# A cross-network recommender kernel: three more matmul tiles as split products, their differences shared with GpSimd, gathers, wrap stores and queue order rearranged

## The chip, the cores and the metric

One core of a Trainium2 chip runs the whole kernel. The metric is the device time of one execution in microseconds (us). Before the change the median of three runs is 794.93 us (794.71 to 799.95).

## The reference, cut to what matters

There are 1024 samples and 39 embedding tables. The kernel looks up one row of 16 numbers per sample and table, `x0[b, i, d]`, and runs two layers of a compressed interaction network and a three-layer tower, all in float32:

```
x0   = stack of tbl_i[ids[:, i]]                    # 1024 x 39 x 16
cur0 = relu(sum_ij x0[b,i,d] x0[b,j,d] W0[i,j,:])   # 128 outputs per (b, d)
next_h, direct0 = split(cur0, 2)                    # 64 and 64
cur1 = relu(sum_ij x0[b,i,d] next_h[b,j,d] W1[i,j,:])
z    = sum over d of concat(direct0, cur1)          # 1024 x 192
h    = relu(concat(z, dense_ctx) @ W_top1 + b1)     # 208 -> 512
h    = relu(h @ W_top2 + b2)                        # 512 -> 256
y    = h @ W_top3
```

## The kernel before, in words

The batch is cut into 32 units of 32 samples. A unit has 512 columns (32 samples x 16 dims), and every tile is up to 128 partitions by 512 columns. The engines run programs of their own, written out by hand, and meet at semaphores.

**Gather and store.** GpSimd looks up the rows with ten indirect DMAs per unit into `emb`, four units deep (`gather`, L159). SP stores them into a DRAM scratch `x_dram`, field by field (`store_x`, L181). Layer 0 wants the fields with a wrap, so 22 rows behind the 39 fields repeat the first ones. For units 0 to 2 SP writes most of them straight from `emb` by three small stores. For later units it waits until the row store has landed and copies from DRAM to DRAM (`wrap_x`, L191).

**Layer 0.** SP loads `own`, `near` and `hop`, copies of the fields on 117 partitions (`load_pair`, L202). ScalarE copies `own` and `hop` into a PSUM tile `factor` (`move_factor`, L296), of which there are two used in turn, in the order of the list `FACTORS`. VectorE multiplies them into `z0`: 4 "near" tiles (L401) and 3 "far" ones (L407). TensorE multiplies these 7 tiles by `w0_sb` as plain float32 (L473, L476). ScalarE applies relu (`relu0`, L281). Half of the result is summed by VectorE (`sum0`, L435), the other half is stored to `h_dram` and loaded back, replicated, as `hid_rep`. Layer 0 runs two units ahead of layer 1.

**Layer 1.** A unit has 20 tiles, in four groups (t = 0 to 3) of five. For each group ScalarE copies the hidden rows into `factor`, and VectorE multiplies `feat_rep` by it. Of the 20 tiles, 9 are plain: the product goes into `zp` (L422) and TensorE multiplies it as float32 (L486), two matmul instructions a tile. The other 11 are split (`SPLIT = (2, 3, 3, 3)`): the product goes into `zs` (L415), ScalarE rounds it to the narrower matmul type as `z_hi` (L294), VectorE makes the difference `z_lo = zs - z_hi` (L430), and TensorE adds three passes: `z_hi` by `w1_hi` (L491), `z_hi` by `w1_lo` (L492) and `z_lo` by `w1_hi` (L496). ScalarE's relu follows (`relu1`, L287), and VectorE sums over the dims (`sum1`, L439).

**Order.** VectorE makes near and far of unit u+2 first and then the groups of unit u, each difference behind the next group's split product. On ScalarE the copies of factors 0 and 1 of a unit stand ahead of `relu1` of the unit before. SP's loop holds, for each u: `load_feat(u+1)`, `load_hidden(u+1)`, `load_pair(u+3)`, `store_hidden(u+2)`, `store_x(u+4)`, `wrap_x(u+4)`. Ahead of the loop SP loads the tower's weights. The tower's three steps (`mlp1` to `mlp3`) run once per four units.

Of the kernel before, what the change touches and what calls it, by code (L numbers as in the profile page):

```python
# [17 lines left out]
EB = 4  # L18
# [8 lines left out]
DIRECT_UNITS = 3  # L27
FIRST_WRAPS = [(STORED, 0, 1, S, P), (STORED + FB - 1, 1, 5, 0, P), (STORED + 5 * FB - 1, 5, 6, 0, (ROWS - STORED - 5 * FB + 1) * S)]
# [3 lines left out]
SPLIT = (2, 3, 3, 3)  # L32
PLAIN = tuple(SI - n for n in SPLIT)
SMAX, PMAX = max(SPLIT), max(PLAIN)
# [3 lines left out]
ZS_BUFS, ZP_BUFS, HI_BUFS, LO_BUFS = 2, 3, 3, 3  # L38
# [13 lines left out]
def tower(nc, table, ids, id_base, w0_ij, w0_ji, w1_split, w1_plain, dense_t, w_top1, b_top1, w_top2, b_top2,  # L52
# [8 lines left out]
    with ExitStack() as ctx:  # L61
# [30 lines left out]
        zp = [sb(f"zp{k}", [P, PMAX, U]) for k in range(ZP_BUFS)]  # L92
        zs = [sb(f"zs{k}", [P, SMAX, U]) for k in range(ZS_BUFS)]
        z_hi = [sb(f"z_hi{k}", [P, SMAX, U], f32r) for k in range(HI_BUFS)]
        z_lo = [sb(f"z_lo{k}", [P, SMAX, U], f32r) for k in range(LO_BUFS)]
# [15 lines left out]
        factor = [ps(f"factor{k}", [P, U]) for k in range(2)]  # L111
        mlp_ps = ps("mlp_ps", [P, M1, RS])
# [11 lines left out]
        x_wrapped = [sem(f"x_wrapped{k}") for k in range(2)]  # L124
# [8 lines left out]
        zp_made = sem("zp_made")  # L133
        hi_made = sem("hi_made")
        lo_made = sem("lo_made")
        cur0_done = sem("cur0_done")
        zp_used = sem("zp_used")
        hi_used = sem("hi_used")
        lo_used = sem("lo_used")
        act0_done = sem("act0_done")  # L140
# [8 lines left out]
        def stored(u):  # L149
            return 16 * sum(1 + (len(FIRST_WRAPS) if v < DIRECT_UNITS else 0) for v in range(u % EB, u + 1, EB))  # L150

        def wrapped(u):
            return 16 * sum(v >= DIRECT_UNITS for v in range(u % 2, u + 1, 2))

        block = ctx.enter_context(nc.Block())

        @block.gpsimd
        def _(pool):
            def gather(u):  # L159
                q = u % EB  # L160
                if u >= EB:
                    pool.wait_ge(x_stored[q], stored(u - EB))
                for g in range(FG):
                    nc.gpsimd.indirect_dma_start(  # L164
                        emb[q][:, g, :], None, table,
                        bass.IndirectOffsetOnAxis(ids_sb[:, u * FG + g:u * FG + g + 1], 0)).then_inc(gathered[q], 16)

            pool.wait_ge(rows_made, 1)
            for u in range(UNITS):
                gather(u)  # L170

        @block.sync
        def _(sp):
# [7 lines left out]
            def store_x(u):  # L181
                q = u % EB
                sp.wait_ge(gathered[q], 16 * FG * (u // EB + 1))
                sp.dma_start(bass.AP(x_dram.tensor, u * X_UNIT, [[DIM, P], [FB * U, FG], [1, DIM]]),
                             emb[q][:, :, :]).then_inc(x_stored[q], 16)
                if u < DIRECT_UNITS:
                    for row, g0, g1, p0, p1 in FIRST_WRAPS:
                        sp.dma_start(bass.AP(x_dram.tensor, u * X_UNIT + row * U, [[DIM, p1 - p0], [FB * U, g1 - g0], [1, DIM]]),
                                     emb[q][p0:p1, g0:g1, :]).then_inc(x_stored[q], 16)

            def wrap_x(u):  # L191
                sp.wait_ge(x_stored[u % EB], stored(u))
                sp.dma_start(bass.AP(x_dram.tensor, u * X_UNIT + STORED * U, [[U, ROWS - STORED], [1, U]]),
                             bass.AP(x_dram.tensor, u * X_UNIT + (STORED - FIELDS) * U, [[U, ROWS - STORED], [1, U]])
                             ).then_inc(x_wrapped[u % 2], 16)

            def wait_x(u):
                sp.wait_ge(x_stored[u % EB], stored(u))
                if u >= DIRECT_UNITS:
                    sp.wait_ge(x_wrapped[u % 2], wrapped(u))  # L200

            def load_pair(u):  # L202
                wait_x(u)
# [30 lines left out]

            store_x(0)
# [9 lines left out]
            sp.dma_start(wt1_sb[0:HALF, 0, :], w_top1[0:HALF, :]).then_inc(mlp_in, 16)  # L245
            sp.dma_start(wt1_sb[:, 1, :], w_top1[HALF:HALF + P, :]).then_inc(mlp_in, 16)
            sp.dma_start(wt1_sb[HALF:DIRECT_DENSE, 0, :], w_top1[HALF + P:, :]).then_inc(mlp_in, 16)
            sp.dma_start(wt2_sb[:], w_top2.rearrange("(k p) m -> p k m", p=P)).then_inc(mlp_in, 16)
            sp.dma_start(wt3_sb[:], w_top3).then_inc(mlp_in, 16)
            sp.dma_start(bt1_sb[:], b_top1).then_inc(mlp_in, 16)  # L250
            sp.dma_start(bt2_sb[:], b_top2).then_inc(mlp_in, 16)
            sp.dma_start(top0[HALF:DIRECT_DENSE, :], dense_t).then_inc(mlp_in, 16)

            for u in range(UNITS):
                if 0 < u < UNITS - 1:
                    load_feat(u + 1)
                if u + 1 < UNITS:
                    load_hidden(u + 1)
# [4 lines left out]
                if u + 4 < UNITS:  # L263
                    store_x(u + 4)
                    wrap_x(u + 4)
# [6 lines left out]
        def _(act):  # L272
# [16 lines left out]
            def round_hi(u, t):  # L289
# [4 lines left out]
                nc.scalar.activation(z_hi[n % HI_BUFS][:, 0:SPLIT[t], :], zs[n % ZS_BUFS][:, 0:SPLIT[t], :], ACT.Copy).then_inc(hi_made, 1)  # L294

            def move_factor(k):  # L296
# [7 lines left out]
                if k >= 2:  # L304
# [5 lines left out]
                    else:  # L310
                        act.wait_ge(zp_made, TJ * v + w + 1)
# [72 lines left out]
        def _(dve):  # L384
# [25 lines left out]
            def make_split(u, t):  # L410
                n, k = TJ * u + t, FACTOR_AT["hid", u, t]
                dve.wait_ge(factor_moved, k + 1)
                if n >= ZS_BUFS:
                    dve.wait_ge(lo_made, n - ZS_BUFS + 1)
                nc.vector.tensor_tensor(zs[n % ZS_BUFS][:, 0:SPLIT[t], :], feat_rep[u % 2][:, 0:SPLIT[t], :],  # L415
                                        factor[k % 2][:].unsqueeze(1).broadcast_to([P, SPLIT[t], U]), ALU.mult).then_inc(zs_made, 1)

            def make_plain(u, t):
                n, k = TJ * u + t, FACTOR_AT["hid", u, t]
                if n >= ZP_BUFS:  # L420
                    dve.wait_ge(zp_used, n - ZP_BUFS + 1)
# [24 lines left out]
            for u in range(UNITS):  # L446
                if 0 < u < UNITS - 2:
                    make_z0_near(u + 2)
                    make_z0_far(u + 2)
                dve.wait_ge(feat_in[u % 2], 16 * (u // 2 + 1))  # L450
                for t in range(TJ):
                    make_split(u, t)
                    if t:
                        make_lo(u, t - 1)
                    make_plain(u, t)
                    if u == 0 and t == 1:
                        make_z0_near(2)
                        make_z0_far(2)
                    if u and t == 2:
                        sum1(u - 1)  # L460
                if u + 2 < UNITS:
                    sum0(u + 2)
                make_lo(u, TJ - 1)
# [3 lines left out]
        def _(pe):  # L467
# [10 lines left out]

            def layer1(u):
                for t in range(TJ):  # L480
                    n = TJ * u + t
                    pe.wait_ge(zp_made, n + 1)
                    if t == 0 and u:
                        pe.wait_ge(act1_done, u)
                    for s in range(PLAIN[t]):
                        last = nc.tensor.matmul(cur1[:], w1_sb[:, P_AT[t] + s, :], zp[n % ZP_BUFS][:, s, :],  # L486
                                                start=t == 0 and s == 0, stop=False)
                    last.then_inc(zp_used, 1)
                    pe.wait_ge(hi_made, n + 1)
                    for s in range(SPLIT[t]):  # L490
                        nc.tensor.matmul(cur1[:], w1_hi[:, S_AT[t] + s, :], z_hi[n % HI_BUFS][:, s, :], start=False, stop=False)  # L491
# [3 lines left out]
                    for s in range(SPLIT[t]):  # L495
# [111 lines left out]
```

## Time and profile before

| | |
|---|---|
| median of three runs | 794.93 us |
| the profiled execution | 798.21 us |
| its span on the core | 796.3 us |
| TensorE, VectorE busy | 744.0, 720.1 us |
| ScalarE, GpSimd busy | 340.1, 394.4 us |
| mean granted TensorE clock | 0.983 |

The page and the views cover one execution, with times in microseconds from the start of the span. "Busy" is the time in which an engine ran at least one instruction. Matmuls are pipelined, so a busy TensorE may still have room. In the names, PE is TensorE, DVE is VectorE, ACT is ScalarE, POOL is GpSimd, and SPq is the queue in which SP issues DMAs.

### The profile page before, as it was taken

The numbers are of one execution on the slowest core, as the hardware profiler recorded it, in microseconds if no ns is written. First come the engines' busy times: TensorE is split into PE (matmuls) and PEld (weight loads), VectorE is DVE, ScalarE is ACT, GpSimd is POOL, SyncE is SP. The second block draws the span as 40 slices with busy tenths as digits, with TensorE's granted clock in tenths as the row PEclk, the third lists the DMA queues.
The fourth block names the chain that finished last, engine by engine and source line by source line (L and its number), as shares of the span: only waits on it lengthen the run. The fifth ranks groups of instructions, "written<-read, shape, count | busy, mean of one in ns | idle before, by whom it ended". The sixth has DMA issues, their size and how long they took to land.

```text
span 796.3 us, 7060 instructions
## 1 busy us (share of the span) xinstructions
PE 744.0 (93%) x2384; PEld 430.3 (54%) x2384; DVE 720.1 (90%) x515; ACT 340.1 (43%) x442; POOL 394.4 (50%) x324
## 2 busy tenths in 40 slices
PE   0846899999999999999999999999999999999997
PEld 0313355555655565556655566556655566556655
DVE  1128399999999999999999999999999999999993
ACT  1012254444444455444444455444544454444542
POOL 6777788765755555566565554566555400000000
PEclk9976899999999999999999999999999999999999
DMA  4486888887777778877777778877777777875500
GB/s 124 120 185 156 188 209 194 189 190 185 195 182 186 181 179 199 206 187 171 182 176 187 181 185 191 208 193 171 175 182 181 180 183 188 202 200 119 126 0 1
DMA packets 81881, 136.16 MB, mean 171 GB/s; under 512 B 52731, under 2 KB 59310, under 8 KB 69908
## 3 DMA queue, kind: packets, MB, share of 16 engines
q1 hardware_dynamic: 71300, 131.74, 67.9%
q0 software_dynamic: 10240, 2.64, 2.8%
q10 hardware_dynamic: 304, 1.31, 0.7%
q8 instruction: 19, 0.31, 0.2%
q14 instruction: 18, 0.15, 0.1%
HBM read 128.71 MB, written 8.20 MB: 172 GB/s over the span
## 4 chain that ended last, share of the span: by engine, by line
PE 78%; ACT 0%; issue 0%; DVE 0%
PE cur L486 27%; PE cur L473 11%; PE cur L496 9%; PE cur L492 9%; PE cur L491 9%; PE cur L476 8%; PE mlp_ps L518 2%; PE mlp_ps L510 2%; PE mlp_ps L525 0%; ACT act L287 0%; ACT h L322 0%; DVE top L439 0%; ACT h L327 0%; ACT low L331 0%
## 5 line engine op out<-in xcount | busy, mean ns | idle before, releaser
L164 POOL DMA_INDIRECT emb<-table,ids_sb x320 | 394.2, 1232 | 232.3 <-DMA x_dram<-emb 137.9
L486 PE MATMUL cur<-zp,w_sb 128*128 128x512 f32 x576 | 271.4, 598 | 8.4 <-DVE zp L422 8.1
L294 ACT ACTIVATE z_hi<-zs 128x1536 fp32r<-128x1536 f32 (+1 forms) x128 | 176.7, 1380 | 108.1 <-DVE zs L415 105.6
L430 DVE TENSOR_TENSOR z_lo<-zs,z_hi 128x1536 fp32r<-128x1536 f32 (+1 forms) x128 | 205.6, 1606 | 12.2 <-ACT z_hi L294 12.2
L415 DVE TENSOR_TENSOR zs<-feat_rep,factor 128x1536 f32<-128x1536 f32 (+1 forms) x128 | 205.1, 1602 | 4.0 <-ACT factor L314 4.0
L491 PE MATMUL cur<-z_hi,w_hi 128*128 128x512 f32 x352 | 190.6, 542 | 2.2 <-ACT z_hi L294 2.2
L422 DVE TENSOR_TENSOR zp<-feat_rep,factor 128x1024 f32<-128x1024 f32 (+1 forms) x128 | 171.0, 1336 | 0.0
L486 PEld LDWEIGHTS cur<-zp,w_sb 128*128 128x128 f32 x576 | 109.3, 191 | 111.6 <-issue 101.0
L314 ACT ACTIVATE factor<-hid_rep 128x512 f32<-128x512 f32 x128 | 76.8, 601 | 168.9 <-DVE z L401 107.2
L492 PE MATMUL cur<-z_hi,w_lo 128*128 128x512 f32 x352 | 139.7, 397 | 0.0
L473 PE MATMUL cur<-z,w_sb 117*128 117x512 f32 x256 | 121.0, 617 | 10.3 <-DVE z L401 10.3
L496 PE MATMUL cur<-z_lo,w_hi 128*128 128x512 f32 x352 | 104.7, 401 | 4.0 <-DVE z_lo L430 3.8
L401 DVE TENSOR_TENSOR z<-near,factor 117x2048 f32<-117x2048 f32 x32 | 72.7, 2271 | 26.4 <-DMA near<-x_dram 26.4
L491 PEld LDWEIGHTS cur<-z_hi,w_hi 128*128 128x128 f32 x352 | 66.8, 190 | 44.3 <-issue 30.2
L492 PEld LDWEIGHTS cur<-z_hi,w_lo 128*128 128x128 f32 x352 | 66.7, 190 | 40.3 <-issue 30.4
L476 PE MATMUL cur<-z,w_sb 117*128 117x512 f32 x192 | 87.6, 592 | 0.0
L473 PEld LDWEIGHTS cur<-z,w_sb 117*128 117x128 f32 x256 | 48.6, 197 | 64.8 <-issue 61.7
L496 PEld LDWEIGHTS cur<-z_lo,w_hi 128*128 128x128 f32 x352 | 66.8, 190 | 21.4 <-DVE z_lo L430 4.8
L476 PEld LDWEIGHTS cur<-z,w_sb 117*128 117x128 f32 x192 | 36.5, 190 | 45.9 <-issue 45.9
L407 DVE TENSOR_TENSOR z<-near,factor 117x1536 f32<-117x1536 f32 x32 | 55.6, 1736 | 0.3 <-ACT factor L314 0.3
L314 ACT ACTIVATE factor<-hop 117x512 f32<-117x512 f32 x32 | 19.3, 602 | 57.3 <-DVE zp L422 35.6
L314 ACT ACTIVATE factor<-own 117x512 f32<-117x512 f32 x32 | 19.3, 602 | 46.8 <-DMA own<-x_dram 23.5
(26 smaller groups left out, 199.2 us busy)
## 6 DMA issues: line engine op xcount, KB each, us to landing
feat_rep<-x_dram SPq DMA_DIRECT2D x32, 1280.0 KB, 8.5
hid_rep<-h_dram SPq DMA_DIRECT2D x31, 1024.0 KB, 13.0
near<-x_dram SPq DMA_DIRECT2D x32, 936.0 KB
own<-x_dram SPq DMA_DIRECT2D x32, 234.0 KB
hop<-x_dram SPq DMA_DIRECT2D x32, 234.0 KB
emb<-table,ids_sb POOLq DMA_INDIRECT x320, 6.7
h_dram<-act SPq DMA_DIRECT2D x30, 128.0 KB, 5.3
x_dram<-emb SPq DMA_DIRECT2D x32, 80.0 KB, 5.5
```

The lines of the kernel that those rows point to most:

```text
L164: nc.gpsimd.indirect_dma_start(emb[q][:, g, :], None, table, bass.IndirectOffsetOnAxis(ids_sb[:, u * FG + g:u * FG + g + 1], 0)).then_inc( ...
L294: nc.scalar.activation(z_hi[n % HI_BUFS][:, 0:SPLIT[t], :], zs[n % ZS_BUFS][:, 0:SPLIT[t], :], ACT.Copy).then_inc(hi_made, 1)
L314: nc.scalar.activation(factor[k % 2][0:rows, :], src, ACT.Copy).then_inc(factor_moved, 1)
L415: nc.vector.tensor_tensor(zs[n % ZS_BUFS][:, 0:SPLIT[t], :], feat_rep[u % 2][:, 0:SPLIT[t], :], factor[k % 2][:].unsqueeze(1).broadcast_to ...
L422: nc.vector.tensor_tensor(zp[n % ZP_BUFS][:, 0:PLAIN[t], :], feat_rep[u % 2][:, SPLIT[t]:, :], factor[k % 2][:].unsqueeze(1).broadcast_to( ...
L430: nc.vector.tensor_tensor(z_lo[n % LO_BUFS][:, 0:SPLIT[t], :], zs[n % ZS_BUFS][:, 0:SPLIT[t], :], z_hi[n % HI_BUFS][:, 0:SPLIT[t], :].bitc ...
L473: nc.tensor.matmul(cur0[:], w0_sb[:, t, :], z0[:, t, :], start=t == 0, stop=False)
L476: last = nc.tensor.matmul(cur0[:], w0_sb[:, t, :], z0[:, t, :], start=False, stop=t == TILES0 - 1)
L486: last = nc.tensor.matmul(cur1[:], w1_sb[:, P_AT[t] + s, :], zp[n % ZP_BUFS][:, s, :], start=t == 0 and s == 0, stop=False)
L491: nc.tensor.matmul(cur1[:], w1_hi[:, S_AT[t] + s, :], z_hi[n % HI_BUFS][:, s, :], start=False, stop=False)
L492: last = nc.tensor.matmul(cur1[:], w1_lo[:, S_AT[t] + s, :], z_hi[n % HI_BUFS][:, s, :], start=False, stop=False)
L496: last = nc.tensor.matmul(cur1[:], w1_hi[:, S_AT[t] + s, :], z_lo[n % LO_BUFS][:, s, :], start=False, stop=t == TJ - 1 and s == SPLIT[t] - 1)
```

## The change

- `SPLIT` becomes (4, 4, 3, 3), 14 tiles, and `PLAIN` (1, 1, 2, 2), 6 tiles. Of the 14 differences VectorE makes 9 (`DVE_LO`) and GpSimd 5 (`POOL_LO`, groups 0 to 2).
- VectorE's split products go to `zs`, now one buffer in PSUM. All other products of a group (`REST`) go into `zr` in SBUF: the plain ones and those whose difference GpSimd makes.
- ScalarE rounds the first part out of `zs` (`round_hi`) and the second out of `zr` (`round_phi`). GpSimd's difference is `z_plo` (`make_plo`). TensorE adds it one group later (`pool_lo`).
- `emb` is six units deep. GpSimd gathers four units at once, and then 2, 3, 3 and 4 gathers between its differences.
- All units get three direct wrap stores from `emb`. `wrap_x` and its waits are gone.
- SP's order: `load_feat(0)` ahead of `store_x(1)`, `load_hidden(1)` ahead of `store_x(3)`, the tower's weights behind unit 1, the row store last in each turn.
- ScalarE: `relu1(u-1)` and the copy of `hop` come ahead of `round_phi(u, 0)` and the copy of factor 1; `own` is copied behind `round_hi(u, 3)`; factor 0 of the next unit is copied last. VectorE: far comes behind the first group's difference, and each difference follows its own products.

```diff
-EB = 4
+EB = 6
-SPLIT = (2, 3, 3, 3)
+DVE_LO = (2, 2, 2, 3)
+POOL_LO = (2, 2, 1, 0)
+SPLIT = tuple(a + b for a, b in zip(DVE_LO, POOL_LO))
-ZS_BUFS, ZP_BUFS, HI_BUFS, LO_BUFS = 2, 3, 3, 3
+ZR_BUFS, HI_BUFS, LO_BUFS, PLO_BUFS = 3, 3, 2, 2
+FIRST_UNITS, POOL_GATHERS = 4, (2, 3, 3, 4)
...
-    FACTORS += _hid[:2] + _own + _hop + _hid[2:] if _u == 0 else _own + _hop + _hid
+    FACTORS += _hid[:2] + _own + _hop + _hid[2:] if _u == 0 else _own + _hid[:1] + _hop + _hid[1:]
...
+        zs = ps("zs", [P, DMAX, U])
...
+            def make_plo(u, t):
+                n, k = TJ * u + t, pooled(u, t)
+                pool.wait_ge(phi_made, k + 1)
+                if k >= PLO_BUFS:
+                    pool.wait_ge(plo_used, k - PLO_BUFS + 1)
+                nc.gpsimd.tensor_tensor(z_plo[k % PLO_BUFS][:, 0:POOL_LO[t], :], zr[n % ZR_BUFS][:, 0:POOL_LO[t], :],
+                                        z_hi[n % HI_BUFS][:, DVE_LO[t]:SPLIT[t], :].bitcast(f32), ALU.subtract).then_inc(plo_made, 1)
 
             pool.wait_ge(rows_made, 1)
+            for k in range(FIRST_UNITS * FG):
+                gather(k)
+            k = FIRST_UNITS * FG
             for u in range(UNITS):
-                gather(u)
+                for t in range(TJ):
+                    if t in POOLED:
+                        make_plo(u, t)
+                    for _ in range(POOL_GATHERS[t]):
+                        if k < min(u + EB, UNITS) * FG:
+                            gather(k)
+                            k += 1
...
-            def wrap_x(u):
-                sp.wait_ge(x_stored[u % EB], stored(u))
...
             store_x(0)
             load_pair(0)
+            load_feat(0)
             store_x(1)
             load_pair(1)
-            load_feat(0)
             store_x(2)
             load_pair(2)
+            load_hidden(1)
+            store_x(3)
             load_feat(1)
-            store_x(3)
-            wrap_x(3)
...
+            def round_phi(u, t):
+                n = TJ * u + t
+                act.wait_ge(zr_made, n + 1)
+                nc.scalar.activation(z_hi[n % HI_BUFS][:, DVE_LO[t]:SPLIT[t], :], zr[n % ZR_BUFS][:, 0:POOL_LO[t], :], ACT.Copy).then_inc(phi_made, 1)
...
+            move("hid", 0, 0)
             for u in range(UNITS):
-                move("hid", u, 0)
-                move("hid", u, 1)
                 round_hi(u, 0)
                 if u:
                     relu1(u - 1)
+                if 0 < u < UNITS - 2:
+                    move("hop", u + 2, 0)
+                round_phi(u, 0)
+                move("hid", u, 1)
+                round_hi(u, 1)
+                if u:
                     move("hid", u, 2)
-                round_hi(u, 1)
+                round_phi(u, 1)
...
+                round_phi(u, 2)
+                round_hi(u, 3)
                 if u + 3 < UNITS:
                     move("own", u + 3, 0)
-                round_hi(u, 3)
-                if u + 3 < UNITS:
-                    move("hop", u + 3, 0)
+                if u + 1 < UNITS:
+                    move("hid", u + 1, 0)
...
-            def make_split(u, t):
+            def make_products(u, t):
                 n, k = TJ * u + t, FACTOR_AT["hid", u, t]
                 dve.wait_ge(factor_moved, k + 1)
-                if n >= ZS_BUFS:
-                    dve.wait_ge(lo_made, n - ZS_BUFS + 1)
+                if n:
+                    dve.wait_ge(lo_made, n)
...
-                if 0 < u < UNITS - 2:
+                ahead = 0 < u < UNITS - 2
+                if ahead:
                     make_z0_near(u + 2)
+                dve.wait_ge(feat_in[u % 2], 16 * (u // 2 + 1))
+                make_products(u, 0)
+                make_lo(u, 0)
+                if ahead:
                     make_z0_far(u + 2)
+                make_products(u, 1)
+                make_lo(u, 1)
+                if u == 0:
+                    make_z0_near(2)
+                    make_z0_far(2)
+                else:
+                    sum1(u - 1)
+                make_products(u, 2)
+                make_lo(u, 2)
+                make_products(u, 3)
                 if u + 2 < UNITS:
                     sum0(u + 2)
-                make_lo(u, TJ - 1)
+                make_lo(u, 3)
...
+            def pool_lo(u, t):
+                n, k = TJ * u + t, pooled(u, t)
+                pe.wait_ge(plo_made, k + 1)
+                for s in range(POOL_LO[t]):
+                    last = nc.tensor.matmul(cur1[:], w1_hi[:, S_AT[t] + DVE_LO[t] + s, :], z_plo[k % PLO_BUFS][:, s, :], start=False, stop=False)
+                last.then_inc(plo_used, 1)
...
+                    if t - 1 in POOLED:
+                        pool_lo(u, t - 1)
                     pe.wait_ge(lo_made, n + 1)
```

## Rows read from the trace of the kernel before

**Rows 1.** The page: busy time of each engine, and DMA share by slice.
```profile
PE 744.0 (93%) x2384; PEld 430.3 (54%) x2384; DVE 720.1 (90%) x515; ACT 340.1 (43%) x442; POOL 394.4 (50%) x324
...
DMA  4486888887777778877777778877777777875500
```

**Rows 2.** Windows: stretch, its length, busy (x instructions) by engine, PEclk, DMA, GB/s.
```profile
60.00:100.00 40.00, 29.77 (x65) 14.94 (x65) 24.24 (x17) 9.40 (x12) 31.16 (x30) 0.77 0.77 171
...
257.68:347.71 90.03, 90.03 (x298) 52.88 (x297) 90.03 (x66) 42.22 (x55) 51.42 (x41) 1.00 0.77 185
```

**Rows 3.** Chain of waits, 240 to 350 us: start, us, what.
```profile
257.68 3.44 PE cur L473 x8
261.12 2.58 PE cur L476 x6
...
267.68 1.72 PE cur L486 x4
...
271.50 1.72 PE cur L486 x4
...
279.12 1.79 PE mlp_ps L510 x16
...
302.35 1.78 PE mlp_ps L518 x16
...
325.56 0.53 PE mlp_ps L525 x4
```

**Rows 4.** VectorE: three groups by form; then its timeline (start, us).
```profile
L430 DVE TENSOR_TENSOR z_lo<-zs,z_hi 128x1536 fp32r<-128x1536 f32 x96 | 167.0, 1740 | 12.2 <-ACT z_hi L294 12.2
...
L430 DVE TENSOR_TENSOR z_lo<-zs,z_hi 128x1024 fp32r<-128x1024 f32 x32 | 38.6, 1207 | 0.0
L415 DVE TENSOR_TENSOR zs<-feat_rep,factor 128x1024 f32<-128x1024 f32 x32 | 38.5, 1203 | 3.6 <-ACT factor L314 3.6
...
142.40 2.27 DVE L401 TENSOR_TENSOR z<-near,factor 117x2048 f32<-117x2048 f32 x1
...
164.77 2.27 DVE L401 TENSOR_TENSOR z<-near,factor 117x2048 f32<-117x2048 f32 x1
```

**Rows 5.** ScalarE: groups by form (count | busy, mean ns | idle before).
```profile
L294 ACT ACTIVATE z_hi<-zs 128x1536 fp32r<-128x1536 f32 x96 | 142.8, 1488 | 86.9 <-DVE zs L415 84.9 <-PE cur L492 1.6
...
L314 ACT ACTIVATE factor<-hid_rep 128x512 f32<-128x512 f32 x128 | 76.8, 601 | 168.9 <-DVE z L401 107.2 <-DVE z L407 30.4 <-DVE zp L422 24.3
...
L294 ACT ACTIVATE z_hi<-zs 128x1024 fp32r<-128x1024 f32 x32 | 33.8, 1058 | 21.2 <-DVE zs L415 20.6 <-PE cur L492 0.5
```

**Rows 6.** Timeline, all engines, 257 to 275 us: gathers and one difference.
```profile
257.95 0.94 POOL L164 DMA_INDIRECT emb<-table,ids_sb  x1 [0.30 <-issue]
...
274.43 3.09 POOL L164 DMA_INDIRECT emb<-table,ids_sb  x1 [0.30 <-issue]
...
274.96 1.74 DVE L430 TENSOR_TENSOR z_lo<-zs,z_hi 128x1536 fp32r<-128x1536 f32 x1
```

**Rows 7.** Timelines of unit 0: VectorE, SP's queue, ScalarE.
```profile
59.66 1.22 DVE L415 TENSOR_TENSOR zs<-feat_rep,factor 128x1024 f32<-128x1024 f32 x1 [3.60 <-ACT factor L314]
...
97.64 2.29 DVE L401 TENSOR_TENSOR z<-near,factor 117x2048 f32<-117x2048 f32 x1 [0.82 <-DMA near<-x_dram]
...
63.09 0.78 SPq L184 DMA_DIRECT2D x_dram<-emb  x1
77.16 0.55 SPq L193 DMA_DIRECT2D x_dram<-x_dram  x1
...
83.08 0.56 SPq L232 DMA_DIRECT2D hid_rep<-h_dram  x1
...
86.26 0.60 ACT L281 ACTIVATE act<-cur 128x512 f32<-128x512 f32 x1 [12.35 <-PE cur L476]
...
93.03 0.60 ACT L314 ACTIVATE factor<-own 117x512 f32<-117x512 f32 x1 [4.80 <-DMA own<-x_dram]
```

**Rows 8.** Timeline of SP's queue: the three wrap stores of unit 1.
```profile
32.66 1.67 SPq L188 DMA_DIRECT2D x_dram<-emb  x3
```

More of the change, by code:

```diff
@@ L37 @@
 P_AT = [sum(PLAIN[:t]) for t in range(TJ)]
-ZS_BUFS, ZP_BUFS, HI_BUFS, LO_BUFS = 2, 3, 3, 3
+POOLED = [t for t in range(TJ) if POOL_LO[t]]
+NPOOLED = len(POOLED)
+ZR_BUFS, HI_BUFS, LO_BUFS, PLO_BUFS = 3, 3, 2, 2
+FIRST_UNITS, POOL_GATHERS = 4, (2, 3, 3, 4)
 DIRECT_DENSE = HALF + DENSE
@@ L91, in tower @@
         z0 = sb("z0", [PAIR0, TILES0, U])
-        zp = [sb(f"zp{k}", [P, PMAX, U]) for k in range(ZP_BUFS)]
-        zs = [sb(f"zs{k}", [P, SMAX, U]) for k in range(ZS_BUFS)]
+        zr = [sb(f"zr{k}", [P, RMAX, U]) for k in range(ZR_BUFS)]
         z_hi = [sb(f"z_hi{k}", [P, SMAX, U], f32r) for k in range(HI_BUFS)]
-        z_lo = [sb(f"z_lo{k}", [P, SMAX, U], f32r) for k in range(LO_BUFS)]
+        z_lo = [sb(f"z_lo{k}", [P, DMAX, U], f32r) for k in range(LO_BUFS)]
+        z_plo = [sb(f"z_plo{k}", [P, LMAX, U], f32r) for k in range(PLO_BUFS)]
         act0 = [sb(f"act0_{k}", [P, U]) for k in range(2)]
@@ L149, in stored, with pooled, pooled_to @@
         def stored(u):
-            return 16 * sum(1 + (len(FIRST_WRAPS) if v < DIRECT_UNITS else 0) for v in range(u % EB, u + 1, EB))
-        def wrapped(u):
-            return 16 * sum(v >= DIRECT_UNITS for v in range(u % 2, u + 1, 2))
+            return 16 * (1 + len(WRAPS)) * (u // EB + 1)
+        def pooled(u, t):
+            return NPOOLED * u + POOLED.index(t)
+        def pooled_to(n):
+            return sum(m % TJ in POOLED for m in range(n + 1))
         block = ctx.enter_context(nc.Block())
@@ L158, in _, with gather @@
         def _(pool):
[L159 removed]
+            def gather(k):
+                u, g = divmod(k, FG)
                 q = u % EB
[L161 removed]
+                if u >= EB and g == 0:
                     pool.wait_ge(x_stored[q], stored(u - EB))
[L163 to L166, printed above, removed]
+                nc.gpsimd.indirect_dma_start(
+                    emb[q][:, g, :], None, table,
+                    bass.IndirectOffsetOnAxis(ids_sb[:, k:k + 1], 0)).then_inc(gathered[q], 16)
+            def make_plo(u, t):
[5 more added lines that the diff above has]
+                                        z_hi[n % HI_BUFS][:, DVE_LO[t]:SPLIT[t], :].bitcast(f32), ALU.subtract).then_inc(plo_made, 1)
             pool.wait_ge(rows_made, 1)
+            for k in range(FIRST_UNITS * FG):
+                gather(k)
+            k = FIRST_UNITS * FG
             for u in range(UNITS):
[L170 removed]
+                for t in range(TJ):
[5 more added lines that the diff above has]
+                            k += 1
         @block.sync
@@ L264, in _ @@
                     store_x(u + 4)
-                    wrap_x(u + 4)
+                if u == 1:
+                    load_tower()
             sp.wait_ge(mlp_act, GROUPS * ROUNDS)
@@ L493, in layer1 @@
                     last.then_inc(hi_used, 1)
+                    if t - 1 in POOLED:
+                        pool_lo(u, t - 1)
                     pe.wait_ge(lo_made, n + 1)
-                    for s in range(SPLIT[t]):
+                    for s in range(DVE_LO[t]):
                         last = nc.tensor.matmul(cur1[:], w1_hi[:, S_AT[t] + s, :], z_lo[n % LO_BUFS][:, s, :], start=False,
-                                                stop=t == TJ - 1 and s == SPLIT[t] - 1)
+                                                stop=t == TJ - 1 and s == DVE_LO[t] - 1)
                     last.then_inc(lo_used, 1)
```

93 lines of the change are left out of this document (39 added, 54 removed).

## The prediction

> **What bounds the kernel now.** I read first the busy shares and the slices of the page: TensorE 93%, VectorE 90%, ScalarE 43%, GpSimd 50%, the DMA engines mostly at 0.7 to 0.8 [rows 1]. Two engines share the bound. The windows say where they do: in a stretch of four units TensorE and VectorE are both busy for all of its 90.03 us, while between 60 and 100 us they are busy for 30 and 24 of 40 us, at a granted clock of 0.77 where the middle has 1.00 [rows 2]. So there are two questions: what a unit costs each of the two engines, and what unit 0 waits for.
>
> **TensorE's cost of a unit** comes from the chain of waits, which cuts the pipelined matmuls into what each adds [rows 3]. Four units go from 257.68 to 347.71. A plain f32 tile is two matmul instructions: x4 in 1.72 us, 0.86 a tile. From one pair of plain tiles (267.68) to the next (271.50) are 3.82 us; less 1.72, three split tiles cost 2.10, that is 0.70 each (three passes of 0.233). Layer 0 costs 3.44 + 2.58 = 6.02. The tower's three steps take 1.79, 1.78 and 0.53, once in four units.
>
> **VectorE's cost of a unit** is the distance of two z0 products in its timeline: 142.40 to 164.77, 22.37 us, without idle time [rows 4]. Against TensorE's 22.51 it is 0.14 shorter, so it can only drift ahead slowly: either engine, relieved alone, would give almost nothing. Three tiles take 1740 ns and two 1207, so a tile is 0.533 and the fixed part 0.14.
>
> **The change, part by part.**
> *14 split tiles for 11.* Three plain tiles become split: 3 x (0.86 - 0.70) = 0.48 us less on TensorE, 22.51 -> 22.03 a unit.
> *Differences moved to GpSimd.* VectorE still makes 20 products a unit and now 9 differences instead of 11, in as many instructions: -2 x 0.533 = -1.07, 22.37 -> 21.30. It gets 0.73 a unit below TensorE, which becomes the one bound.
> *Products in PSUM.* No row has VectorE write to PSUM. The multiply reads its factor from PSUM and takes 1203 to 1207 ns, like the difference that reads SBUF only [rows 4]; ScalarE's copy of 512 elements into PSUM takes 601 ns, its relu out of PSUM 0.60 [rows 5, 7]. Nearest rows say no cost; the other end is doubling of the streaming part, 9 x 0.533 = 4.8 a unit. I take 0. A cost up to 0.73 a unit (0.18 for each of the four instructions) is covered by TensorE. With a single buffer, the next product also has to wait for the difference before it; where they are neighbours (tiles 2 and 3) the overlap of 0.06 is lost: nothing.
> *ScalarE.* Rounding becomes 9 tiles in four instructions and 5 in three: 3 x 1.058 + 1.488 + 2 x 1.058 + 0.60 (a copy of one tile) = 7.4 us for 1.058 + 3 x 1.488 = 5.5 [rows 5]. Its load goes from about 10.6 (43% of 796 over 32 units) to 12.5 of 22: covered. But its queue matters: relu1 of the unit before (waiting for TensorE) now stands ahead of the hop copy, of round_phi and of the copy of factor 1. After TensorE's last pass of a unit come relu 0.60, hop copy 0.60 and z0 far 1.74: 2.94 us and what drain and semaphores add, while TensorE runs the near tiles for 3.44. It fits, with less than 0.5 to spare. Since far comes 6.2 us after the last difference instead of 2.2, TensorE has to trail VectorE by some 4.6 us, once: +2 us.
> *GpSimd.* A gather is 0.94 + 0.30 idle, 12.4 us for ten [rows 6]. No row has arithmetic there. TensorE's unit of 22.03 leaves 9.6 for five tiles, 1.9 us each. The nearest row is VectorE's 0.53 a tile, which bounds it from below; from above nothing does. What counts is only on which side of 1.9 it falls, over three times the nearest row, and I take it to be below. Then the difference of tile t is ready long before TensorE, which takes it a whole tile later (about 10 us after its products): hidden. If a tile took over 1.9 us, everything would follow GpSimd.
> *The port.* One gather takes 3.09 us instead of 0.94. It began at 274.43 and ended at 277.52, 0.82 after the end (276.70) of a difference with two SBUF operands, z_lo<-zs,z_hi [rows 6]; gathers under products, whose factor is in PSUM, take 0.94. In the changed kernel no two-input VectorE instruction has both inputs in SBUF, so that neither gathers nor differences on GpSimd should meet it. The Trainium skill (SBUF — State Buffer, the section on the two separate sides) calls this an exclusive lock of a shared port pair, held against GpSimd by a VectorE instruction in a 2-port mode or with two SBUF inputs. By that rule, moving `zs` to PSUM is what lets the GpSimd part run at all; the sum would be the same.
> *Gathers and SP.* The direct wraps add three small stores for each unit behind unit 2 (1.67 us of SP's time [rows 8]) and remove wrap_x with its wait for the row store. That wait is SP's cork: store at 63.09, wrap at 77.16, 13 us with the load of the hidden rows queued behind it until 83.08 [rows 7]. In the middle SP has slack both ways, so this is worth nothing there. Gathers go ahead by 12 for each unit's 10, tied to the differences; unit 4's last is issued only after the difference of tile 2 in unit 0, near 90, and SP stops there for it, with near(4) loaded at about 108, when VectorE wants it: 0 to 3 us, I take 0, absorbed by TensorE's backlog.
>
> **The start.** VectorE begins layer 1 of unit 0 at 59.66 and unit 1's z0 at 97.64: 38 us for a unit of 22 [rows 7]. It waits for near(2), for the rounding behind relu0 (86.26), and for the rounding that stands behind own(3) (93.03, idle 4.80 for its DMA). The change puts both differences of tiles 0 and 1 ahead of z0 of unit 2, round_hi of tile 3 ahead of own(3), and the hidden load ahead of store_x(3). Followed through: start near 60 as before (the relu of unit 1 and the hidden load still gate it; feat(0), moved ahead, delays near(1) by 2 to 4 us but clears the queue for the h store); z0 of unit 2 at 69 to 73; layer 0 on a slow TensorE until 79 to 80; relu0 then, instead of 86.3; difference of tile 2 to 82, tile 3 and sum0 another 5: unit 1 begins at 88 to 89, some 9 us earlier. Ends: 3 (if near(2) or own(3) land no earlier) and 13.
>
> **Sum**, on the profiled execution: -9 (start) - 31 x 0.48 = -14.9 + 2 = -21.9; 798.21 (span 796.3) -> 776.3. That execution lies 3.3 above the median of 794.93, so the median becomes 773.0.
>
> **Rivals.**
> 1. *Only the start is gained*: VectorE loses what it won, through PSUM writes at 0.27 or more an instruction, or waits for ScalarE. It is then at 22.4 a unit again: 795 - 7 = 788. For: ScalarE's longer queue; against: 0.73 of slack. 0.10.
> 2. *Only the steady part is gained*: the queues of the start shift the wait to near(1), near(4) or the gathers: 795 - 13 = 782. 0.12.
> 3. *Both come full* and gathers and loads run smoother: -13 - 15 = 767 or a little less. 0.07.
> 4. *GpSimd becomes the bound* (slower side). It decides above 1.9 us a tile. At 2.5, nearly five times VectorE's: 12.4 + 12.5 = 24.9 a unit, +2.4 x 30 = +72, less the start's 8: 859. For it: the difference is software on a slow engine, and ten gathers fill half of it. The Trainium skill (GPSIMD Engine Reference, the section on engine selection) advises VectorE for elementwise work, GpSimd being about twice slower with two inputs, and its table has 4497 ns for 2048 elements; an estimate by that is 1.1 us a tile, which would leave the forecast standing. 0.08.
> 5. *The port is taken whatever the operands*: five tiles of 1.0 (between VectorE's 0.53 and the 1.9 above) stop VectorE for 5.0, 21.3 + 5.0 = 26.3, +3.8 x 30 = +114: about 900. Against it: gathers under products are not held. 0.03.
> That the change doesn't do what it says (split tiles no cheaper on TensorE) would be rival 1's number.
>
> **Numbers.** Forecast 773, chance 0.60, its own range 766 to 782 (start 3 to 13, steady 12 to 15). The range 764 to 788 takes in rivals 1, 2 and 3. 1% (7.9 us) is about what can be told from no change: faster means below 787.0. 0.60 + 0.12 + 0.07 and a little of rival 1 give 0.80; same 0.08; slower 0.12.
>
> **What would show it.** Four units in the middle in 88.1 us with TensorE without gaps; VectorE at about 21.3 busy a unit and idle ahead of z0 far (waiting for the hop copy); no gather longer than 0.94 under a difference; GpSimd's two-tile difference under 3.8 us; z0 near of unit 3 at 88 to 89. Wrong would be made visible by TensorE waiting for z_plo, by two-tile products into PSUM over 1.4 us, or by gaps ahead of layer 0's far tiles each unit.

## The result and the profile after

The changed kernel takes 790.96 us (median of 11 runs, 788.23 to 793.47), the kernel before 797.7 us beside it (11 runs, 793.29 to 805.19). The ratio is 0.9909, 95% interval 0.9879 to 0.9938. The interval lies below 1, but the gain is 0.9% instead of the 2.8% of the forecast. By the forecast's own line (faster means below 787.0) that is no change, and it is outside its range of 764 to 788. The profiled executions stand 10 us apart (788.23 against 798.21), the medians 6.7. The account below is that of the profiled executions, for which the sum had said -21.9.

The page has TensorE still at 93%, VectorE two points lower and GpSimd at 63%:

```profile
PE 731.8 (93%) x2480; PEld 449.0 (57%) x2480; DVE 692.0 (88%) x515; ACT 379.1 (48%) x538; POOL 498.5 (63%) x420
```

The chain of waits of the changed kernel, at the near tiles of layer 0 (start, us):

```profile
166.64 3.44 PE cur L505 x8
...
254.88 3.44 PE cur L505 x8
...
343.12 3.44 PE cur L505 x8
...
696.08 3.44 PE cur L505 x8
718.85 3.44 PE cur L505 x8
```

And two points of the same view of the kernel before:

```profile
167.18 3.67 PE cur L473 x8
...
707.82 3.44 PE cur L473 x8
```

Four units in the middle take 343.12 - 254.88 = 88.24 us, where they took 90.03 [rows 2]; the forecast said 88.1. The middle is as predicted, to 0.04 us a unit, and by the window TensorE (the first of the busy times) is busy for all of it, VectorE (the third) for 85.94:

```profile
254.88:343.12 88.24, 88.24 (x309) 55.10 (x309) 85.94 (x65) 46.87 (x67) 62.12 (x52) 1.00 0.79 188
```

The start isn't as predicted. Here is VectorE's timeline at the near product of units 3 to 6 of layer 0 (the number in brackets is the idle time ahead of it):

```profile
88.22 2.27 DVE L431 TENSOR_TENSOR z<-near,factor 117x2048 f32<-117x2048 f32 x1
...
111.09 2.29 DVE L431 TENSOR_TENSOR z<-near,factor 117x2048 f32<-117x2048 f32 x1 [0.64 <-DMA near<-x_dram]
...
140.20 2.29 DVE L431 TENSOR_TENSOR z<-near,factor 117x2048 f32<-117x2048 f32 x1 [7.54 <-DMA near<-x_dram]
...
161.69 2.27 DVE L431 TENSOR_TENSOR z<-near,factor 117x2048 f32<-117x2048 f32 x1
```

The first stood at 97.64 before [rows 7] and comes 9.4 us earlier, at the place that was forecast (88 to 89). The last is that of unit 6. It stood at 164.77 [rows 4] and comes only 3.1 us earlier. In between VectorE idles 7.54 us for one load. The whole account, in us against the kernel before:

| stretch | measured | in the sum |
|---|---|---|
| to VectorE's near product of unit 3 | -9.4 | -9 |
| from there to that of unit 6, three units | +6.3 | -1.4 |
| TensorE's distance behind it (4.95 for 2.41) | +2.5 | +2 |
| 24 units in the middle (167.18 to 707.82, 166.64 to 696.08) | -11.2 | -11.5 |
| the end (88.48 and 90.32 behind these) | +1.8 | -1.9 |
| total | -9.9 | -21.9 |

What happened in the second row is in SP's queue (start, us to issue). Here are turns 1 and 2 of its loop:

```profile
101.33 0.50 SPq L242 DMA_DIRECT2D h_dram<-act  x1
113.58 0.38 SPq L213 DMA_DIRECT2D x_dram<-emb  x1
...
115.72 0.59 SPq L253 DMA_DIRECT2D wt_sb<-w_top  x1
...
119.89 0.59 SPq L237 DMA_DIRECT2D feat_rep<-x_dram  x1
120.59 0.55 SPq L249 DMA_DIRECT2D hid_rep<-h_dram  x1
...
122.13 0.82 SPq L227 DMA_DIRECT2D near<-x_dram  x1
```

From 101.8 to 113.58 SP stands for the gathers of unit 5. The view of SP's waits from 100 to 141 us (us in total, times, longest) has this stop and the next:

```profile
SPq L213 <- DMA emb<-table,ids_sb: 25.8, 2, 14.1
```

Behind the first come the store, eight loads for the tower (its weights, biases and dense inputs, 1 MB), and within four microseconds `feat`, hidden rows, `own`, `near` and `hop` of the units ahead, 3.7 MB behind one another. VectorE takes `near` at 140.2, 18 us after it was issued. It had been done with its unit at 132.66. The next stop, for the gathers of unit 6, is the longest (14.1 us, until 138.51). It costs VectorE nothing visible: `near` of unit 6 is not waited for, and no later one either.

The end is in VectorE's timeline too. In unit 30 there is no layer 0 of a later unit for TensorE to work on, and factor 1 is copied only behind the relu of unit 29:

```profile
741.94 1.23 DVE L445 TENSOR_TENSOR zs<-feat_rep,factor 128x1024 f32<-128x1024 f32 x1 [3.15 <-ACT factor L338]
```

Of the rest, the groups by form show GpSimd's new price, and its gathers:

```profile
L176 POOL DMA_INDIRECT emb<-table,ids_sb x320 | 304.7, 952 | 88.3 <-issue 77.7 <-DVE ids_sb L416 3.6 <-PE cur L515 0.3
...
L185 POOL TENSOR_TENSOR z_plo<-zr,z_hi 128x1024 fp32r<-128x1024 f32 x64 | 152.5, 2384 | 143.9 <-ACT z_hi L318 143.6
L445 DVE TENSOR_TENSOR zs<-feat_rep,factor 128x1024 f32<-128x1024 f32 x96 | 116.9, 1217 | 5.0 <-ACT factor L338 4.7
...
L185 POOL TENSOR_TENSOR z_plo<-zr,z_hi 128x512 fp32r<-128x512 f32 x32 | 41.0, 1282 | 38.7 <-PE cur L515 29.5 <-ACT z_hi L318 9.1
```

A two-tile difference takes 2384 ns on GpSimd, 1.2 us a tile. A product into PSUM takes 1217 ns, where the same product into SBUF took 1203 before [rows 4]. The mean gather is down to 952 ns from 1232 (394.2 us over 320). Three of them take over 1 us (at most 1.86), all begun in the first 16 us, and none later.

### The profile page after: what moved, and what is told of

It is laid out like the page before. It is cut to its first block, busy times and chain, and to the rows that moved or that the text cites. A ratio compares the mean times of both kernels' runs of the same rounds, so it can differ in the third digit from the quotient of the medians.

```text
span 786.4 us, 7725 instructions
## 1 busy us (share of the span) xinstructions
PE 731.8 (93%) x2480; PEld 449.0 (57%) x2480; DVE 692.0 (88%) x515; ACT 379.1 (48%) x538; POOL 498.5 (63%) x420
## 4 chain that ended last, share of the span: by engine, by line
PE 83%; DMA 5%; DVE 4%; POOL 3%; issue 2%; SPq 1%; ACT 1%; ACTq 0%; DVEq 0%; POOLq 0%
PE cur L525 19%; PE cur L505 14%; PE cur L532 12%; PE cur L533 12%; PE cur L508 10%; PE cur L539 8%; PE cur L515 4%; DMA near<-x_dram 3%; POOL emb L176 3%; PE mlp_ps L553 2%; DVE zr L450 2%; PE mlp_ps L561 2%; DMA emb<-table,ids_sb 1%; DVE zs L445 1%; DVE z_lo L458 1%
## 5 line engine op out<-in xcount | busy, mean ns | idle before, releaser
L176 POOL DMA_INDIRECT emb<-table,ids_sb x320 | 304.7, 952 | 88.3 <-issue 77.7
L185 POOL TENSOR_TENSOR z_plo<-zr,z_hi 128x1024 fp32r<-128x1024 f32 (+1 forms) x96 | 193.6, 2016 | 182.6 <-ACT z_hi L318 152.7
L313 ACT ACTIVATE z_hi<-zs 128x1024 fp32r<-128x1024 f32 (+1 forms) x128 | 145.2, 1135 | 283.9 <-DVE zs L445 283.9
L532 PE MATMUL cur<-z_hi,w_hi 128*128 128x512 f32 x448 | 229.7, 513 | 0.0
L450 DVE TENSOR_TENSOR zr<-feat_rep,factor 128x1536 f32<-128x1536 f32 (+1 forms) x128 | 206.1, 1610 | 0.0
L525 PE MATMUL cur<-zr,w_sb 128*128 128x512 f32 x384 | 187.6, 597 | 9.2 <-DVE zr L450 9.2
L458 DVE TENSOR_TENSOR z_lo<-zs,z_hi 128x1024 fp32r<-128x1024 f32 (+1 forms) x128 | 172.3, 1346 | 13.6 <-PE cur L539 8.6
L445 DVE TENSOR_TENSOR zs<-feat_rep,factor 128x1024 f32<-128x1024 f32 (+1 forms) x128 | 173.3, 1354 | 8.3 <-ACT factor L338 4.7
L525 PEld LDWEIGHTS cur<-zr,w_sb 128*128 128x128 f32 x384 | 72.5, 191 | 66.5 <-issue 51.0
L318 ACT ACTIVATE z_hi<-zr 128x1024 fp32r<-128x1024 f32 (+1 forms) x96 | 87.6, 913 | 21.9 <-DVE zr L450 17.5
L539 PEld LDWEIGHTS cur<-z_lo,w_hi 128*128 128x128 f32 x288 | 54.1, 188 | 13.2
```

Of the source, the lines that this page charges most:

```text
L176: nc.gpsimd.indirect_dma_start(emb[q][:, g, :], None, table, bass.IndirectOffsetOnAxis(ids_sb[:, k:k + 1], 0)).then_inc(gathered[q], 16)
L185: nc.gpsimd.tensor_tensor(z_plo[k % PLO_BUFS][:, 0:POOL_LO[t], :], zr[n % ZR_BUFS][:, 0:POOL_LO[t], :], z_hi[n % HI_BUFS][:, DVE_LO[t]:SPL ...
L313: nc.scalar.activation(z_hi[n % HI_BUFS][:, 0:DVE_LO[t], :], zs[:, 0:DVE_LO[t], :], ACT.Copy).then_inc(hi_made, 1)
L445: nc.vector.tensor_tensor(zs[:, 0:DVE_LO[t], :], feat_rep[u % 2][:, 0:DVE_LO[t], :], factor[k % 2][:].unsqueeze(1).broadcast_to([P, DVE_LO ...
L450: nc.vector.tensor_tensor(zr[n % ZR_BUFS][:, 0:REST[t], :], feat_rep[u % 2][:, DVE_LO[t]:, :], factor[k % 2][:].unsqueeze(1).broadcast_to( ...
L458: nc.vector.tensor_tensor(z_lo[n % LO_BUFS][:, 0:DVE_LO[t], :], zs[:, 0:DVE_LO[t], :], z_hi[n % HI_BUFS][:, 0:DVE_LO[t], :].bitcast(f32), ...
```

## The experiments

Each run's ratio is to the kernel before, which ran on the same chip. The changed kernel's is 0.991.

**48 gathers first.** GpSimd makes eight more gathers ahead of its first difference, in time in which it stood idle.

```diff
-FIRST_UNITS, POOL_GATHERS = 4, (2, 3, 3, 4)
+FIRST_GATHERS, POOL_GATHERS = 48, (2, 3, 3, 4)
...
-            for k in range(FIRST_UNITS * FG):
+            for k in range(FIRST_GATHERS):
```

> The changed kernel with 48 gathers ahead of GpSimd's first difference instead of 40. In the changed kernel GpSimd stood idle for 10.73 us ahead of that difference, and SP later waited until 113.58 us for the gathers of unit 5. Theory A (the start's gain of 9 us was lost because SP stands for the gathers of unit 5 and only then issues the loads of unit 3): the eight extra gathers fit into the idle time, SP stores unit 5 near 103 us, near of unit 5 lands before VectorE wants it at 132.7, and the wait of 7.54 us ahead of that z0 goes: about 7 us less than the changed kernel, a ratio to the kernel before near 0.982. Theory B (DMA traffic, not SP's order, holds the near load): near lands no earlier than 137 us and the ratio stays at 0.991.

Measured: 782.07 us, ratio 0.9766 (0.9724 to 0.9807). VectorE's near products and SP's queue in this run:

```profile
93.01 2.27 DVE L431 TENSOR_TENSOR z<-near,factor 117x2048 f32<-117x2048 f32 x1
...
136.97 2.27 DVE L431 TENSOR_TENSOR z<-near,factor 117x2048 f32<-117x2048 f32 x1
```

```profile
106.65 0.59 SPq L213 DMA_DIRECT2D x_dram<-emb  x1
...
113.49 0.59 SPq L237 DMA_DIRECT2D feat_rep<-x_dram  x1
114.19 0.55 SPq L249 DMA_DIRECT2D hid_rep<-h_dram  x1
...
123.38 0.82 SPq L227 DMA_DIRECT2D near<-x_dram  x1
```

From the near product of unit 3 to that of unit 5 it takes 43.96 us, against 51.98 in the changed kernel: 8.0 us less, with no idle time ahead of it. This run began unit 3 later (93.01 for 88.22), so its profile gains only part of that (a span of 782.9 for 786.4 us). SP no longer stands for the gathers. Its `near` load is not issued earlier (123.38 for 122.13), and yet VectorE takes it at 136.97 without waiting, less than 14 us after. What changed is the time between it and what stands ahead of it: `feat` and the hidden rows are issued 6.4 us earlier. The tower's weights are in this queue as before. The windows show the bunching. The DMA engines' share (last but one number) in the changed kernel is 0.93 from the issue of `near` until VectorE has it, and 0.73 here:

```profile
123.00:140.00 17.00, 13.84 (x51) 9.24 (x49) 9.56 (x8) 5.10 (x7) 13.10 (x12) 1.00 0.93 214
```

```profile
123.00:137.00 14.00, 14.00 (x49) 8.74 (x48) 13.90 (x13) 7.72 (x11) 12.29 (x10) 1.00 0.73 183
```

So theory A holds, with the wait gone and a ratio even lower than its 0.982. Theory B's outcome (0.991) is refuted, but its mechanism has a part: it is the traffic bunched by SP's stop that holds the load, not a late issue.

**The tower's weights later.**

```diff
-                if u == 1:
+                if u == 3:
                     load_tower()
```

> The changed kernel with the tower's weights loaded behind unit 3 instead of unit 1. Theory A (SP stands for the gathers): SP still waits until 113.6 us, the loads of unit 3 are issued 4.2 us earlier and without 1 MB ahead of them, so near of unit 5 lands about 8 us earlier (132) and the wait of 7.54 us mostly goes: ratio to the kernel before 0.982 to 0.984. Theory B (the general DMA load of feat, hidden, own, near and hop together is what takes 18 us): it lands 4 us earlier, ratio about 0.987.

Measured: 790.06 us, 0.9871 (0.9828 to 0.9915), an interval that overlaps the changed kernel's. The wait did not go, it was divided:

```profile
139.25 2.29 DVE L431 TENSOR_TENSOR z<-near,factor 117x2048 f32<-117x2048 f32 x1 [2.74 <-DMA near<-x_dram]
...
188.56 2.29 DVE L431 TENSOR_TENSOR z<-near,factor 117x2048 f32<-117x2048 f32 x1 [5.26 <-DMA near<-x_dram]
```

The near product of unit 5 waits 2.74 instead of 7.54, and that of unit 7, whose load now stands behind the weights, waits 5.26. SP still stands for the gathers here (11.7 us, until 117.22). So the size of the 7.54 had two parts: the weights made most of it, but only behind a stop, since with 48 gathers first they stand in the same place and nothing waits. Moved behind another stop, they delay another unit.

**Both, and the copy of factor 1 early in the last two units.** Only the third edit is shown.

```diff
                 round_hi(u, 0)
+                if u >= UNITS - 2:
+                    move("hid", u, 1)
                 if u:
                     relu1(u - 1)
...
                 round_phi(u, 0)
-                move("hid", u, 1)
+                if u < UNITS - 2:
+                    move("hid", u, 1)
```

> 48 gathers first, the tower's weights behind unit 3, and in the last two units ScalarE copies factor 1 ahead of the relu of the unit before. In the changed kernel VectorE idled 3.15 us for that copy in unit 30, with no layer 0 on TensorE to cover it. Theory: start as in the two runs above (7 us) and 3 us more at the end, 10 us under the changed kernel, a ratio near 0.978. Rival: with the start's wait gone, TensorE trails VectorE by the same 5 us and the end is bounded by VectorE's 17.4 us a unit anyway: 7 to 8 us in all, 0.981.

Measured: 779.24 us, 0.9731 (0.9688 to 0.9774), with the forecast's ratio of 773.0 to 794.93 (0.972) inside. VectorE's wait of 3.15 us in unit 30 is gone (0.58 is the longest there). From TensorE's last near tiles to the end of the span the run takes 64.9 us (714.61 to 779.5), the changed kernel 67.7 (718.69 to 786.4), the kernel before 65.4 (730.88 to 796.3). The near tiles in TensorE's timeline, in this run and in the changed kernel:

```profile
714.61 3.60 PE L508 MATMUL cur<-z,w_sb 117*128 117x512 f32 x8
```

```profile
718.69 3.60 PE L505 MATMUL cur<-z,w_sb 117*128 117x512 f32 x8
```

So the end gives 2.8 us, and it is this copy that gives it: the run with 48 gathers alone, without it, takes 67.7 (715.25 to 782.9). This version is the fastest of the study with the next one, and both beat both kernels.

**The load of `feat` for unit 0 where it was**, on top of these three.

```diff
             load_pair(0)
-            load_feat(0)
             store_x(1)
             load_pair(1)
+            load_feat(0)
```

> The same as the run with all three edits, but feat of unit 0 is loaded behind the loads of unit 1, as in the kernel before. In the changed kernel near of unit 1 was multiplied at 48.85 us against 43.26 before, and layer 1 of unit 0 began at 61.84 against 59.66. Theory: that came from the 1280 KB moved ahead; unit 0 begins about 2 us earlier, and so does all behind it: 2 us under the run with three edits. Rival: layer 1 of unit 0 then waits for feat and for the hidden rows whose store stands behind it (hidden rows landed at 58.96 before), and nothing is gained or 1 us lost.

Measured: 779.04 us, 0.9736 (0.9691 to 0.9782): no difference. In its trace `near` of unit 1 is multiplied at 43.85 instead of 53.81, and yet unit 0's factor comes only 5.8 us earlier (59.69 for 65.53), because it then waits 4.63 us for the hidden rows. The near product of unit 3 stands at 87.69 for 92.36. The profiled spans differ by 3.2 us, the medians by 0.2. The profiled execution is the slowest of its six in the run with three edits (781.44), and is below the median here (778.17). What the profiles show as a gain the runs don't confirm, and the question stays open.

**11 split tiles again.**

```diff
-POOL_LO = (2, 2, 1, 0)
+POOL_LO = (0, 1, 1, 0)
...
-                round_phi(u, 0)
```

> The changed kernel with 11 split tiles again (POOL_LO = (0, 1, 1, 0)): GpSimd makes 2 differences, VectorE still 9, all orders as changed. Theory (in the middle TensorE alone sets the time, 0.16 us saved by each split tile): four units take 90.0 to 90.2 us in the middle against 88.24, VectorE idles more, and the kernel takes some 13 us more than the changed one: ratio to the kernel before 1.005 to 1.01. Rival (the gain in the middle came from VectorE's two differences less): four units stay at 88.2 and the ratio at 0.991.

Measured: 805.3 us, 1.009 (1.0057 to 1.0122), 1.8% above the changed kernel. Its chain of waits:

```profile
260.45 3.44 PE cur L504 x8
...
350.49 3.44 PE cur L504 x8
```

Four units take 90.04 us, as in the kernel before, though VectorE has its two differences less. So the whole gain of the middle is TensorE's, 1.80 us over twelve tiles, 0.15 for each (the forecast had 0.16). That VectorE's relief is needed for it follows from VectorE's 22.37 a unit [rows 4], above 22.06; no run has 14 split tiles with all differences on VectorE. The run also shows that all other edits together, as they stand in the changed kernel, cost more than they bring.

**`zs` in SBUF.**

```diff
-        zs = ps("zs", [P, DMAX, U])
+        zs = sb("zs", [P, DMAX, U])
```

> The changed kernel with zs in SBUF instead of PSUM, so that VectorE's difference again has two SBUF inputs. Theory (such an instruction and GpSimd exclude each other): gathers of up to 3 us and GpSimd differences of over 2.4 us under a z_lo return, and z_lo instructions last up to 2.4 us more where GpSimd's difference came first; VectorE's slack of 0.6 us a unit goes and four units take 90 to 98 us, ratio 1.0 to 1.08. Rival (only gathers are held, no compute instruction): all VectorE durations stay at 1.21 and 1.74, four units take 88.2, ratio 0.991.

Measured: 798.97 us, 1.0018 (0.9984 to 1.0052). Four units take 88.85 us instead of 88.24, less than the 90 of the theory's lower end. The hold itself is in the trace. The timeline and the window of four units:

```profile
342.13 1.31 POOL L185 TENSOR_TENSOR z_plo<-zr,z_hi 128x512 fp32r<-128x512 f32 x1
342.30 2.76 DVE L458 TENSOR_TENSOR z_lo<-zs,z_hi 128x1536 fp32r<-128x1536 f32 x1
```

```profile
342.30:431.15 88.85, 88.52 (x311) 55.02 (x309) 86.92 (x65) 47.09 (x68) 76.26 (x53) 1.00 0.80 187
```

A difference of 1.74 us on VectorE, begun at 342.30 while GpSimd's ran, ended at 345.06. That is 1.62 us behind GpSimd's end at 343.44, nearly its whole length, so it did next to nothing until then. The mean gather is back at 1236 ns. But in the middle of this run only one z_lo in four units is that long, and four units are 0.6 us longer. More is lost before: from the near product of unit 5 to that of unit 8 (142.10 to 212.09) VectorE takes 70.0 us, against 64.9 (140.20 to 205.13) in the changed kernel, and five z_lo of 2.3 to 2.8 us fall there. The theory was right in its mechanism for gathers and for VectorE, and its price in the middle too high. GpSimd's own differences were not held: the longest takes 2.43 us, as in the changed kernel.

**GpSimd's differences made twice.** The first goes into a tile that nobody reads.

```diff
+        z_more = sb("z_more", [P, LMAX, U], f32r)
...
+                if k:
+                    pool.wait_ge(plo_made, k)
+                nc.gpsimd.tensor_tensor(z_more[:, 0:POOL_LO[t], :], zr[n % ZR_BUFS][:, 0:POOL_LO[t], :],
+                                        z_hi[n % HI_BUFS][:, DVE_LO[t]:SPLIT[t], :].bitcast(f32), ALU.subtract)
                 nc.gpsimd.tensor_tensor(z_plo[k % PLO_BUFS][:, 0:POOL_LO[t], :], zr[n % ZR_BUFS][:, 0:POOL_LO[t], :],
```

> The changed kernel with each difference on GpSimd made twice, first into a tile that nobody reads. It measures the break-even of the forecast (1.9 us a tile): one tile then costs 2.4 us instead of 1.2. Ten gathers 12.5 us and twice 6.05 us make 24.6 us a unit, above TensorE's 22.06, and 27.1 in the first ten units, where twelve gathers go with one unit. Theory: GpSimd becomes the bound, TensorE waits for z_plo, four units take 98 to 109 us while there are gathers, the kernel 860 to 885 us. Rival: the looseness of buffers covers it and it stays under 820.

Measured: 846.27 us, 1.0584 (1.0521 to 1.0648), between theory and rival. The window of four units, and the wait that appears (us in total, times and longest, from 200 to 700 us):

```profile
338.92:435.42 96.50, 89.83 (x310) 54.65 (x309) 86.03 (x65) 46.75 (x67) 85.85 (x65) 1.00 0.77 173
```

```profile
PE cur L520 <- POOL z_plo L190: 30.1, 22, 1.9
```

At 2.4 us a tile GpSimd is the bound: 24.1 us a unit where the theory said 24.6 and more. The first units, whose turns have twelve gathers, were expected at 27.1 each. By the kernel's own limit (`min(u + EB, UNITS) * FG`) that is only turns 0 to 4, not ten, and from the near product of unit 5 to that of unit 7 (145.93 to 190.68), turns 3 and 4, VectorE takes 22.4 a unit. The break-even of the forecast (rival 4) exists: the price of 1.2 us is below it, and 2.4 is above. Its place, 1.9, was not measured.

**Far right behind near**, on top of the three edits, as in the kernel before. ScalarE's copies of `hop` and factor 0 move with it (not shown).

```diff
-    FACTORS += _hid[:2] + _own + _hop + _hid[2:] if _u == 0 else _own + _hid[:1] + _hop + _hid[1:]
+    FACTORS += _hid[:2] + _own + _hop + _hid[2:] if _u == 0 else _own + _hop + _hid
...
                     make_z0_near(u + 2)
+                    make_z0_far(u + 2)
...
-                if ahead:
-                    make_z0_far(u + 2)
```

> The kernel with 48 gathers first, tower's weights behind unit 3 and the copy of factor 1 early in the last two units, and in addition layer 0's far product right behind the near one, as in the kernel before (hop copied behind own, factor 0 behind near). In the changed kernel TensorE trails VectorE by 4.95 us where it trailed by 2.41 at the same unit before. Theory: the order near, first group, far makes TensorE trail by 2.5 us more, once; with far first it is gained back: 2 to 3 us under the run with three edits (ratio 0.973), 0.970. Rival: ScalarE's queue (factor 0 now waits for near, round_hi behind it) delays VectorE, or the units stay at 88.24 and the end comes no earlier: ratio 0.973 or more.

Measured: 781.52 us, 0.977 (0.9729 to 0.9811), not under the run with three edits. TensorE trails VectorE by 2.42 us again (161.60 behind 159.18), but VectorE now waits for the factor once in every unit:

```profile
93.05 2.27 DVE L433 TENSOR_TENSOR z<-near,factor 117x2048 f32<-117x2048 f32 x1
...
145.48 1.23 DVE L447 TENSOR_TENSOR zs<-feat_rep,factor 128x1024 f32<-128x1024 f32 x1 [0.48 <-ACT factor L338]
...
159.18 2.27 DVE L433 TENSOR_TENSOR z<-near,factor 117x2048 f32<-117x2048 f32 x1
```

Three units take it 66.13 us, 22.04 each, against 65.45 (92.36 to 157.81) in the run with three edits. TensorE reaches its near tiles of unit 6 at 161.6 here and at 161.9 there. The distance between the two engines is a symptom and no loss of its own. The rival holds.

## Why the prediction was wrong, point by point

- **What bounds the kernel: right.** TensorE alone sets the middle. 88.24 us for four units against 88.1, and the run with 11 split tiles gives 90.04. VectorE's load of 21.5 a unit (85.94 over four) is close to the 21.3 of the sum.
- **The costs: right.** Products into PSUM take 1217 ns for 1203, as the nearest rows said. For GpSimd's tile the forecast had only a side, under 1.9 us. It takes 1.2, over twice its nearest row (VectorE's 0.53), and no two-tile difference is over the 3.8 named. The Trainium skill (GPSIMD Engine Reference, the section with the side-by-side cycle accounting) measures 4497 ns for 2048 elements, from which the forecast had an estimate of 1.1.
- **The port: right.** No gather is held any more behind the first 16 us, and with `zs` in SBUF held gathers and held VectorE differences are both there. The rule of the Trainium skill (SBUF — State Buffer, the section on the two separate sides) is an exclusive lock by whoever starts first. The trace agrees: 2.76 us for 1.74, ended 1.62 behind the other's end.
- **The start up to unit 3: right in size** (9.4 for 9, at 88.22 for 88 to 89) in the profile of the changed kernel, and in part by luck. In six of the eight other profiles the same point lies at 90.1 to 93.1, so this execution's start was one of the early ones, and the medians' difference (6.7) is smaller than that of the profiles (9.9). The term that varies was sized too low: moving `feat` of unit 0 ahead was to delay `near` of unit 1 by 2 to 4 us. It is multiplied at 43.26 in the kernel before, at 48.85 in the changed one, and at 48.9 to 54.1 in the seven other runs with this order (43.85 with the order put back).
- **"SP stops there for it ... 0 to 3 us, I take 0": the step that failed.** The stop was seen and priced for unit 4 alone, where it cost 0.64. It comes again in the next turn, for unit 5, with the tower's weights, `feat` and hidden rows of unit 3 and the pair of unit 5 behind it. It cost 7.54 us there, and TensorE's backlog did not absorb it: the stretch of three units took 6.3 us more than before, where the sum had 1.4 less. With 48 gathers first the stretch from unit 3 to unit 5 is 8.0 us shorter. It was also said that wrap_x's absence is worth nothing in the middle because SP has slack, without asking in which unit that slack begins.
- **The end: missed.** The sum gave all 31 units the gain of the middle. In the last two there is no layer 0, and what was called covered (the copy of factor 1 behind relu1) is uncovered: 3.15 us, of which the early copy brings back 2.8. The end is 1.8 us longer than before, where the sum had 1.9 less.
- **TensorE's trail of +2: its size right (2.5), its meaning not.** With far right behind near the trail is 2.42 again, and the run is no faster.
- **The rivals.** None of them was what happened. "Only the steady part" came nearest: it named near(4) and the gathers as the danger, but counted the 31 units' gain as certain and came to 782.

With the two failed steps mended, in the run with three edits, the ratio is 0.9731, and the forecast's was 0.972. That they agree so closely is in part luck: in the profile of that run the start gives 5.3 us instead of 9 (92.36 for 97.64), and its span is 16.8 us under that of the kernel before, not 21.9.

## What to carry to other kernels

Follow a queue that was seen to stop once through its next turns too, until it is ahead of its users. What it issues after the stop comes in a bunch and can delay a load late in the bunch, even if that one is issued on time. A cost called covered is covered only in units that contain the cover: go through the first and the last ones separately. An engine relieved to below the other's load bought nothing by itself here (90.04 for 90.03); by the sum, it is what lets the other's saving through.

## What the runs showed of the hardware that was not expected

- A VectorE difference with two SBUF inputs, begun while a GpSimd `tensor_tensor` ran, did next to nothing until that one's end (342.30 to 345.06 for an instruction of 1.74 us, with GpSimd's end at 343.44). VectorE's products and differences with one input in PSUM, beside which GpSimd's ran all the time in the changed kernel, keep their 1.21 to 1.23 and 1.73 to 1.76 us.
- Gathers issued by GpSimd are held by such instructions as well (3.09 us for 0.94 [rows 6]). Over all 320 the mean was 1232 ns before, 952 in the changed kernel and 1236 with `zs` back in SBUF. The 280 ns are 90 us of GpSimd time in all. That they cost the kernel before nothing is argued from GpSimd's 50% load and not shown.
- GpSimd's f32 difference costs 2384 ns for 1024 elements and 1282 for 512. By a straight line through the two, an estimate, that is 1.1 us per 512 elements and 0.18 fixed.
